# Early projections one pair later, maxima by two products, and rings of two and three banks

## What was changed

The projections of pairs 0 and 1 move from the first and third early step to the second and fourth; the additions of GpSimd stand in the same steps for both queries and keys, and the split in parts follows one step later. The maxima of a batch become eight rows of 256 by two products, where they were four rows of 512 by four, and two transfers bring them to their places. First scores use banks 2 and 3 throughout (before: 2 and 3 for the first batch, then 2, 3 and 4). Transposed scores use banks 4, 5 and 6 up to the last two batches, then 5 and 6 as before.

```diff
-            eng.wait_ge(x_mrow[b % NSLOT], 16 * (b // NSLOT + 1))
+            eng.wait_ge(x_mrow[b % NSLOT], 32 * (b // NSLOT + 1))
...
         def s1_bank(g):
-            return 2 + (g % 2 if g < 8 else g % NS1)
+            return 2 + g % NS1
+
+        def s2_bank(i):
+            return 4 + i % NS2 if i < S2_SEAM else 5 + i % 2
+
+        def wait_s2_bank(pe, i):
+            wait_free(pe, x_exp, i, NS2 if i < S2_SEAM else 2)
...
-        NS1 = 3
+        NS1, NS2, S2_SEAM = 2, 3, 8 * (B - 2)
...
             def max_rows(b):
                 sp.wait_ge(x_mte, done(b))
-                sp.dma_start(qs[59:72:4, b % NSLOT].rearrange("p g q -> p (g q)").bitcast(F32),
-                             mrow[:, b % 2].rearrange("p g q -> p (g q)").bitcast(F32)).then_inc(x_mrow[b % NSLOT], 16)
+                for gr in range(2):
+                    sp.dma_start(qs[59:72:4, b % NSLOT, gr].bitcast(F32),
+                                 mrow[4 * gr:4 * gr + 4, b % 2].bitcast(F32)).then_inc(x_mrow[b % NSLOT], 16)
...
             def x_early(i):
-                if i < 4:
-                    rotated(i // 2, i % 2)
-                if i:
-                    low_part((i - 1) // 2, (i - 1) % 2)
+                for w in range(2):
+                    if i in (1, 3):
+                        rotated(i // 2, w)
+                    if i in (2, 4):
+                        low_part(i // 2 - 1, w)
...
-                a.copy(mrow[:, b % 2].rearrange("p g q -> p (g q)"), bank[0:XH // 2, b % 2, :]).then_inc(x_mte, 1)
+                a.copy(mrow[:, b % 2], bank[0:XH, b % 2, 0:D]).then_inc(x_mte, 1)
...
             def x_early(i):
-                if i:
-                    high_part((i - 1) // 2, (i - 1) % 2)
+                if i in (2, 4):
+                    high_part(i // 2 - 1, 0)
+                    high_part(i // 2 - 1, 1)
...
             def x_early(i):
-                if i in (0, 2):
+                if i in (1, 3):
                     rotate(i // 2, 0, 6)
                     rotate(i // 2, 1, 5)
...
-                    if n in (3, 5):
-                        pe.wait_ge(x_rope[1], done((n - 3) // 2))
+                    if n in (4, 6):
+                        pe.wait_ge(x_rope[1], done((n - 4) // 2))
...
-                for gr in range(2):
-                    for c in range(2):
-                        last = mm(bank[0:XH // 2, b % 2, D * gr + P * c:D * gr + P * c + P], nmax[:, b % 2, c, 4 * gr:4 * gr + 4], ident_r[:],
-                                  start=True, stop=True, skip_group_check=True)
+                for c in range(2):
+                    last = mm(bank[0:XH, b % 2, P * c:P * c + P], nmax[:, b % 2, c, :], ident_r[:],
+                              start=True, stop=True, skip_group_check=True)
...
             def x_early(i):
-                if i in (0, 2):
+                if i in (1, 3):
                     n = i // 2
...
-                        wait_free(pe, x_max, 8 * b + t, NS1 if b else 2)
-                        if 8 * b + t == 8:
-                            pe.wait_ge(a_sum, done(NPAIR - 2))
+                        wait_free(pe, x_max, 8 * b + t, NS1)
...
-                        wait_free(pe, x_exp, 8 * mb + tb, 2)
+                        wait_s2_bank(pe, 8 * mb + tb)
```

More of the change, by code:

```diff
@@ L126, in build @@
         ident_r = sb("ident_r", [P, P], F32R)
-        mrow = sb("mrow", [XH // 2, 2, 2, D], F32R)
+        mrow = sb("mrow", [XH, 2, D], F32R)
         ld_x, ld_w = [sem("ld_x0"), sem("ld_x1")], [sem("ld_wq"), sem("ld_wkv")]
@@ L358, in _ @@
                 sp.dma_start(kmx[59 + 4 * e:68 + 4 * e:8, :, :, e, :].rearrange("p s g q -> p (s g) q").bitcast(F32),
-                             mrow[0:2, 0, 0, :].rearrange("p (o q) -> p o q", o=1).to_broadcast((2, 2 * NSLOT, D)).bitcast(F32)).then_inc(x_consts, 16)
+                             mrow[0:2, 0, :].rearrange("p (o q) -> p o q", o=1).to_broadcast((2, 2 * NSLOT, D)).bitcast(F32)).then_inc(x_consts, 16)
             sp.wait_ge(zeroed, 2)
@@ L632, in x_step @@
                             wait_free(sc, x_pv, 4 * mb + 2 * (tb // 4) + 1, 4)
-                        a.activation(px[:, tb // 4, S2_HEAD[tb % 4]].rearrange("p c q -> p (c q)"), bank[:, 5 + tb % 2, :], ACT.Exp,
+                        a.activation(px[:, tb // 4, S2_HEAD[tb % 4]].rearrange("p c q -> p (c q)"), bank[:, s2_bank(i), :], ACT.Exp,
                                      scale=float(XD) ** -0.5).then_inc(x_exp, 1)
@@ L768, in _ @@
             link(v.memset(wait_here[:], 1.0))
-            v.tensor_copy(mrow[0:2, 0, 0, :], wait_here[0:2].to_broadcast((2, D)))
+            v.tensor_copy(mrow[0:2, 0, :], wait_here[0:2].to_broadcast((2, D)))
             v.memset(kmx[:].bitcast(F32), 0.0).then_inc(kmx_zero, 1)
@@ L1258, in scores @@
                             pe.wait_ge(a_sum, done(NPAIR - 1))
-                        wait_free(pe, x_exp, 8 * mb + tb, 2)
+                        wait_s2_bank(pe, 8 * mb + tb)
                         for c in range(2):
-                            last = mm(bank[:, 5 + tb % 2, D * c:D * c + D], kmx[r, s, gr, j % 2, P * c:P * c + P], qs[r, s, gr, :],
+                            last = mm(bank[:, s2_bank(8 * mb + tb), D * c:D * c + D], kmx[r, s, gr, j % 2, P * c:P * c + P], qs[r, s, gr, :],
                                       start=True, stop=True, skip_group_check=True)
```

## The program it belongs to

```python
x = _layernorm(x + attn(x, Wq, Wk, Wv, Wo))
# cross-attention, b = 16, channels of a head 8, positions 256
q = rotary(split_heads(proj(x, Wq, bq)))
k = rotary(split_heads(proj(ctx, Wk, bk)))
v = split_heads(proj(ctx, Wv, bv))
p = softmax(einsum('bhtc,bhsc->bhts', q, k) / sqrt(8))
x = _layernorm(x + proj(einsum('bhts,bhsc->bhtc', p, v), Wo, bo))
x = _layernorm(x + moe(rmsnorm(x)) + shared(rmsnorm(x)))
```

## The kernel as it stood

| | |
|---|---|
| time, median of 3 | 285.5 us (285.34 to 285.99) |
| profiled execution | 285.8 us, its span 284.0 us |
| busy in the span | TensorE 271.9, VectorE 202.5, ScalarE 156.4, GpSimd 148.5 us |
| busy in 133 to 147 us (about one pair of cross-attention) | TensorE 13.94, VectorE 12.22, ScalarE 11.44, GpSimd 10.34 us |
| granted clock of TensorE | 1.00 in every stretch looked at |
| row maxima (L834), 128 of them | 684 ns each |
| exponentials (L633), 128 of them | 595 ns each |
| copy of the maxima rows (L613) | 570 ns, 16 times |
| issue of their transfer (L384) | 638 ns, 16 times |

### One profiled run, no edit

The page is one execution under the profiler, slowest core; times in us unless marked ns, Lnnn a source line. Parts: engine busy times, 40 slices in busy tenths (PEclk is TensorE's granted clock), DMA queues, the critical chain, the costliest instruction groups (busy, mean ns, idle before and its releaser), DMA issues.

```text
span 284.0 us, 6502 instructions
## 1 busy us (share of the span) xinstructions
PE 271.9 (96%) x2386; PEld 188.2 (66%) x2386; DVE 202.5 (71%) x443; ACT 156.4 (55%) x325; POOL 148.5 (52%) x238
## 2 busy tenths in 40 slices
PE   8999979999999999999999999999999999999991
PEld 7437867777665555555555545555778888888991
DVE  6646867866888797989988998553776464677454
ACT  1125837572458787879788777675634313232321
POOL 8069267763696464687868739501721193122004
PEclk9999999999999999999999999999999999999999
DMA  6992940144123242414132300000422004122102
GB/s 208 333 164 56 313 167 3 76 123 162 52 87 123 82 128 80 129 79 130 75 116 91 112 26 5 1 2 2 150 74 74 3 0 143 48 74 74 39 0 74
DMA packets 19618, 26.11 MB, mean 92 GB/s; under 512 B 3300, under 2 KB 13844, under 8 KB 19588
## 3 DMA queue, kind: packets, MB, share of 16 engines
q1 hardware_dynamic: 19588, 25.71, 28.7%
HBM read 20.11 MB, written 5.42 MB: 90 GB/s over the span
## 4 chain that ended last, share of the span: by engine, by line
PE 74%; DVE 7%; POOL 6%; issue 5%; ACT 3%; SPq 3%; DMA 1%; POOLq 0%; ACTq 0%; DVEq 0%
PE bank L1135 10%; PE bank L1307 8%; PE bank L1372 7%; PE bank L1249 7%; PE bank L1317 7%; PE bank L1261 6%; PE bank L1040 5%; PE bank L1107 3%; PE bank L1154 3%; PE bank L1057 2%; PE bank L1093 2%; PE bank L1069 2%; PE bank L1029 2%; PE bank L1200 2%; SPq L379 2%
## 5 line engine op out<-in xcount | busy, mean ns | idle before, releaser
L834 DVE TENSOR_REDUCE b_nmax<-bank 128x2 fp32r<-128x512 f32 x128 | 82.0, 684 | 14.2 <-PE bank L1249 13.6
L633 ACT ACTIVATE b_px<-bank 128x512 f32<-128x512 f32 x128 | 71.9, 595 | 27.6 <-PE bank L1261 26.8
L1261 PE MATMUL bank<-b_qs,b_kmx 64*128 64x256 f32 x256 | 51.2, 318 | 1.0 <-DMA b_qs<-b_mrow 0.6
L1249 PE MATMUL bank<-b_kmx,b_qs 64*128 64x512 f32 x128 | 48.3, 450 | 0.2
L1135 PE MATMUL bank<-b_px,b_vst 128*32 128x256 f32 x512 | 40.9, 391 | 0.0
L1261 PEld LDWEIGHTS bank<-b_qs,b_kmx 64*128 64x128 f32 x256 | 32.8, 185 | 6.9 <-ACT b_px L633 3.7
L1249 PEld LDWEIGHTS bank<-b_kmx,b_qs 64*128 64x128 f32 x128 | 23.0, 184 | 16.2 <-issue 7.7
L1372 PE MATMUL bank<-b_w_hi,b_kmx 128*128 128x256 f32 x144 | 26.7, 284 | 0.0
L718 ACT CAST b_kmx<-b_hilo 128x512 fp32r<-128x512 f32 (+1 forms) x20 | 11.5, 577 | 25.8 <-DVE b_hilo L911 25.8
L441 POOL TENSOR_TENSOR b_xst<-b_mv,b_half 128x1 f32<-128x1 f32 x16 | 3.4, 212 | 41.0 <-DVE b_mv L776 41.0
L1307 PE MATMUL bank<-b_hT,b_w_hi 128*128 128x512 f32 (+1 forms) x80 | 23.8, 381 | 0.0
(11 more groups left out here) (149 smaller groups left out, 572.6 us busy)
## 6 DMA issues: line engine op xcount, KB each, us to landing
xscr<-b_hilo SPq DMA_DIRECT2D x8, 512.0 KB, 2.6
b_cx<-wrows SPq DMA_DIRECT2D x16, 256.0 KB, 3.2
b_qs<-xscr SPq DMA_DIRECT2D x24, 128.0 KB, 2.7
b_kmx<-xscr SPq DMA_DIRECT2D x48, 64.0 KB, 2.5
w_raw<-in_wgu SPq DMA_DIRECT2D x9, 256.0 KB, 4.1
w_raw<-in_wdn SPq DMA_DIRECT2D x9, 128.0 KB, 4.3
a_xT<-in_xT SPq DMA_DIRECT2D x2, 512.0 KB, 5.1
b_x<-in_x SPq DMA_DIRECT2D x1, 1024.0 KB, 11.0
```

The source lines that it names most:

```text
L633: a.activation(px[:, tb // 4, S2_HEAD[tb % 4]].rearrange("p c q -> p (c q)"), bank[:, 5 + tb % 2, :], ACT.Exp, scale=float(XD) ** -0.5).th ...
L834: v.tensor_reduce(nmax[:, (k + 1) % 2, c, 4 * gr + 2 * hp:4 * gr + 2 * hp + 2], bank[:, s1_bank(8 * (m + 1) + t), :].rearrange("p (h k) -> ...
L1249: mm(bank[:, s1_bank(8 * b + t), :], qs[r, b % NSLOT, gr, P * c:P * c + P], kmx[r, b % NSLOT, gr].rearrange("p e k -> p (e k)"), start=Tru ...
L1261: last = mm(bank[:, 5 + tb % 2, D * c:D * c + D], kmx[r, s, gr, j % 2, P * c:P * c + P], qs[r, s, gr, :], start=True, stop=True, skip_grou ...
```

## On the chip

Change in run time: +0.84%.

The kernel after takes 289.3 us in the median of four executions (286.06 to 290.88) against 285.7 us before; the ratio is 1.0084, with a 95% interval of 1.0049 to 1.012. The profiled execution of after is the shortest of the four, 286.06 us with a span of 284.1 us and a mean granted clock of 0.997; the other three had mean clocks of 0.991, 0.990 and 0.978. A mean of 0.991 or less is called low.

A forecast was written before the change was run, and what follows sets the result against it. TensorE was taken to bound cross-attention, from about 90 to 175 us. The terms -1.5 -1.5 +0.3 -3 +2 sum to -3.7 us, of which about three were trusted, giving 282.5 us, range 279.0 to 286.0.

The forecast's parts named there:

- Early projections: Self-attention: one pair later, the 1.51 us TensorE idle ahead of the first projections closes and first-score loads come forward; -1.5 us.
- Rings: Cross-attention score banks: a third for transposed scores, -3 us; one fewer for first scores, +2 us.
- one bank less for the first scores: Cross-attention: first scores already wait for maxima, 15 times for 5.1 us; with fewer banks those waits grow, +2 us.
- the -3: Cross-attention: a third bank for transposed scores hides about 0.5 us of ScalarE's bias and exponential waits in six pairs.
- The rival: Cross-attention: two banks lock TensorE to VectorE, losing 0.5 us in each of 15 batches, near 287 us; slower, chance 0.16.
- Maxima: Cross-attention: two products instead of four, 0.34 to about 0.22 us per batch, in some 13 of 16 batches; -1.5 us.
- the transfer: Maxima rows in cross-attention: a second transfer adds about 0.64 us of issue, partly paid by ScalarE's shorter copy; +0.3 us.

## Looking back

### Why the prediction was wrong

The forecast was 282.5 us, within 279.0 to 286.0, and faster with a chance of 0.75. The kernel became slower instead (ratio 1.0084, 1.0049 to 1.012; 289.3 us in the median of four executions, 288.4 in ten more, 285.7 before). The main cause is the ring of two banks for the first scores. The two rings alone, put into the kernel before, took it from 285.7 to 288.1 us (ratio 1.0078); the rest of the change without them took 284.4 us (0.9915). These parts, -1.3 and +2.4 us, give 286.8 us, and the five executions of the whole change at a full clock (a mean granted clock of 0.994 or above) took 286.06 to 287.1 us. What the medians have above 286.8 us, 1.6 to 2.5 us, goes with low clocks: the nine executions with a mean of 0.991 or less took 288.06 to 290.88 us.

**Early projections, forecast -1.5 us: right.** The idle time of 1.51 us ahead of the first projections vanished, and cross-attention began 1.56 us earlier. With this part alone every batch kept that lead, and the median fell by 1.1 us (284.6 against 285.7; ratio 0.9963, with an interval of 0.9926 to 1.0000 that just reaches no change).

**Rings, forecast -3 for a third bank of transposed scores and +2 for one bank less for the first scores: this is the step that failed, and the -3 in it most of all.** Measured, the rings cost 2.4 us together. With the transposed scores put back on two banks the stretch from batch 2's maxima to batch 11's took 0.8 to 0.9 us more, that from batch 3 to batch 15 up to 0.6, so of the 3 us at most 0.9 were seen; one bank less for the first scores then costs between 2.4 and 3.3 us, an estimate from the two, where 2 were charged. What the third bank is worth in the first two batches stays open, since the clock fell there in that trace.

The -3 came from reading a wait in the chain as time to be won: in the chain that ended last, ScalarE's bias and exponential stand with 0.93 us once per pair, and the forecast took 0.5 us of it in six pairs. But in the kernel before, transposed scores waited for exponentials 2.2 us in all between 90 and 180 us, and these are waits of weight loads, with products still running ahead of them. TensorE's products stood idle for 0.24 us of the 66 us from 92 to 158 us, so where TensorE bounds, as the forecast itself said, there was next to nothing to win. At one of these exponentials the products (start, us) go on with a gap of 0.05 us:

```profile
128.89 0.39 PE L1249 MATMUL bank<-b_kmx,b_qs 64*128 64x512 f32 x1
129.33 0.50 PE L1261 MATMUL bank<-b_qs,b_kmx 64*128 64x256 f32 x2
```

The biases and exponentials did leave the chain from 118 to 135 us. But first scores, maxima, transposed scores and the products with the values are issued by one TensorE in one order, and the next thing in that order was a first score that needed a bank from VectorE. Waits of first scores for maxima went from 5.1 to 10.2 us between 90 and 180 us, and the chain shows the place: a reciprocal of 0.26 us, a product of 0.29 and a maximum of 0.61 on VectorE, then the first score. Between 92 and 158 us TensorE was idle for 2.40 us with the rings alone, 0.24 before.

**The rival named this mechanism; its chance was too small and its size too large.** "Two banks lock TensorE to VectorE" was named as the way to slower, near 287 us, with 0.5 us lost in each of 15 batches; slower had a chance of 0.16. It should have been the main case: VectorE's maxima took 5.5 us per batch out of about 7.2, other VectorE work of up to 0.87 us fell between them, and a ring of two leaves, as an estimate from these durations, one maximum of 0.68 us of slack. But its 287 us were reached by luck. It had 7.5 us of loss eat 5.7 us of gains; the loss was 2.4 us and the gains 1.3, and the two errors cancel in the 286.06 to 287.1 us at a full clock. The entry, the first batches of cross-attention, was overlooked altogether. There VectorE did twelve maxima back to back in 7.27 us in the kernel before, and with two banks TensorE does not refill in time: 1.45 of the ring's 2.4 us were lost by batch 2. Giving the entry its third bank back (with the maxima as before) won 1.0 us by batch 2, of which 0.6 were left at batch 11.

**Maxima, forecast -1.5 us and +0.3 for the transfer: mis-sized.** The products shrank as forecast, from 0.34 to 0.22 us per batch. From batch 2's maxima to batch 11's the kernel with early projections and two products took 64.86 us, with the early projections alone 65.30: 0.05 us per batch, about half of the 0.09 that the forecast comes to (1.2 us in 13 batches). The second transfer was priced by its own 0.64 us, partly hidden. On SyncE's queue the maxima rows of batch 12 stand behind two transfers of batch 11 and ten loads, and TensorE's products stood idle for these rows for 0.3 to 1.9 us in five traces with two transfers (0.3 and 0.7 in the two of the whole change), 0.2 to 0.8 us in five with one. Since the ranges overlap, what the second transfer adds is not shown.

**The granted clock, not in the forecast.** The trace of the kernel before showed a granted clock of 1.00 up to the last products, and the forecast took it as given. Executions of the whole change had a mean clock of 0.991 or less nine times in 14, the kernel before 7 times in 66. With the maxima put back as before, rings and early projections as changed, it came in none of six, and the median was 286.4 us. No low execution of the whole change itself was traced; the falls were seen in two kernels close to it. In the trace with two banks for both rings the clock was at 0.50, 1.2 GHz, from 78 to 88 us, right behind a stretch in which TensorE was busy for 3.30 of 4 us; in the trace with the entry in three banks it was at 0.50 from 166 to 173 us, right behind one of 2.54 of 4. The Trainium skill, page "TensorE: Matmul & The Clock Gate", section "What's actually happening", says that a monitor of TensorE's recent activity chooses between 1.2 and 2.4 GHz; these two traces agree, with the levels 0.50 and 1.00 and the hole ahead of each fall.

What stays open is which of the falls is the usual one in the whole change. Rings alone had one low clock in ten, early projections alone three in ten (0.990 and 0.991), early projections with the maxima one in ten, early projections with the rings none in six; all three together nine in 14, five in ten with the entry in three banks, and none in ten with the entry in three banks and the maxima as before. Two traces of the whole change have the hole in the entry (busy 3.29 of 4 us) at a full clock, and one with the rings undone had the later hole (2.21 of 4 us, from 162 to 166 us) at a full clock. So a fall came behind a hole both times that one was traced, but a hole doesn't force it, and that the maxima's part is needed for the frequent low clocks is shown by the counts only. Why it is needed was not isolated.

### What to carry to other kernels

Before a wait in the chain is forecast as time to be won, read how long the engine that bounds the stage stands idle: here it was 0.24 us of 66, against 3 us of forecast. A bank taken from one ring and given to another moves the wait; before counting the bank that is won, follow the in-order engine to its next instruction and ask what that one waits for, with the busiest consumer's longest side job as the slack that the shorter ring must cover. Look at the entry of a stage separately: where VectorE works back to back, more than half of the ring's cost fell into two batches. When holes are opened in TensorE, time several executions and read the granted clock of each, since one trace at a full clock (286.06 us here) hides what the others pay.

### What the runs showed of the hardware that was not expected

The granted clock fell to 0.50 for 10.2 us in one trace and 6.8 us in another, although TensorE was still busy for most of the time ahead: in the first no idle time of its products in the hole was over 0.60 us. The 512-column first scores took 736 ns each in that stretch, 472 in the mean of the whole change; those ten microseconds go with about 3 us of the kernel's time (17.36 us from batch 0's maxima to batch 2's, 14.12 in the whole change at a full clock). Products in 79 to 88 us of that trace (busy us, mean ns | idle before, releaser):

```profile
L1255 PE MATMUL bank<-b_kmx,b_qs 64*128 64x512 f32 x8 | 5.1, 736 | 0.4 <-DVE b_nmax L843 0.4
...
L1162 PE MATMUL bank<-b_x,b_xwp 64*64 64x256 f32 x8 | 2.0, 645 | 0.0
```

One of the ten loads of a pair does not always issue in the usual 0.60 us: the last took 1.77 us in the trace with the entry in three banks, another 1.38 us in the kernel before, and the six loads of keys took 3.78 to 5.08 us in all, for the last pair in six traces. What queues behind them on SyncE, as the maxima rows do, is issued that much later.
